# Two of four own token tiles centred on VectorE and scaled on ScalarE, with 12 warm-up products and another order of steps

## The edit

ON_DVE = 2 tiles are normed by VectorE as before. For the other two, VectorE subtracts the mean ahead of the root, and ScalarE multiplies by the root. The warm-up has 12 products in place of 15, and the three texts of steps are in another order (their beginnings are shown; later on, steps such as `own`, `squares`, `max`, `low`, `sub`, `vnorm`, Y and y stand some places earlier or later).

```diff
-WARM_UP = 15
+WARM_UP = 12
+ON_DVE = 2
...
 PE_TEXT
-    xT0 L0 qkv0 qkv1 L1 qkv2 qkv3 L2 L3 L4 xT1 L5 L6 xT2 D0 L7 stackT0 stackT1 D1 stackT2 D2 xT3 stackT3 A0 A1 D3 D4
+    xT0 L0 qkv0 qkv1 L1 qkv2 qkv3 L2 L3 xT1 L4 xT2 L5 L6 L7 D0 stackT0 D1 stackT1 D2 stackT2 xT3 D3 A0 stackT3 A1 D4
...
 ACT_TEXT
-    phi0 wqh xT0 phi1 L0 qkv0 qkv1 phi2 phi3 qkv2 qkv3 L1 L2 rmsS L3 L4 xT1 L5 values L6 xT2 D0 L7 stackT0 stackT1 D1
-    stackT2 D2 xT3 A0 A1 D3 stackT3 D4 xT4 A2 A3 D5 D6 A4 xT5 A5 D7 A6 A7 xT6 A8 D8 D9 yT0 A9 A10 D10 xT7 A11 A12 D11
+    phi0 norm0 wqh xT0 phi1 L0 qkv0 qkv1 phi2 qkv2 qkv3 phi3 L1 L2 rmsS L3 xT1 L4 xT2 L5 L6 L7 values D0 stackT0 D1
+    stackT1 D2 stackT2 xT3 D3 A0 A1 stackT3 D4 xT4 A2 A3 D5 D6 xT5 A4 A5 D7 A6 A7 A8 xT6 D8 D9 yT0 A9 A10 D10 xT7 A11
...
 DVE_TEXT
-    stats0 phi0 norm0 wq xT0 stats1 phi1 stats2 norm1 phi2 diff1 phi3 rmsA norm2 rmsB diff2 rmsC xT1 split0 xT2 stats3
-    split1 norm3 diff3 stats4 stats5 xT3 norm4 diff4 D0 norm5 D1 xT4 diff5 D2 stats6 D3 norm6 xT5 diff6 stats7 D4 D5
+    stats0 centre phi0 norm0 wq xT0 stats1 phi1 stats2 norm1 phi2 diff1 norm2 rmsA diff2 phi3 rmsB stats3 xT1 rmsC
+    split0 xT2 norm3 split1 diff3 stats4 stats5 xT3 D0 norm4 diff4 norm5 D1 diff5 xT4 D2 stats6 D3 xT5 norm6 diff6
...
                 for t in range(TT):
-                    if n == 0:
+                    if n == 0 and t < ON_DVE:
                         pe.wait_ge(norm_out, t + 1)
+                    if n == 0 and t >= ON_DVE:
+                        pe.wait_ge(own_scaled, t - ON_DVE + 1)
...
+            def scale_tokens():
+
+                act.wait_ge(rstd_out, 1)
+                for t in range(ON_DVE, TT):
+                    act.wait_ge(centred, t - ON_DVE + 1)
+                    nc.scalar.activation(xn[:, t, :], xn[:, t, :], ACT.Copy, scale=rstd[:, 0, t:t + 1]).then_inc(own_scaled, 1)
...
+            def centre_tokens():
+
+                dve.wait_ge(aggr_out, TT)
+                for t in range(ON_DVE, TT):
+                    nc.vector.tensor_scalar(xn[:, t, :], x[:, t, :], mean_var[:, 0, t, 0:1], None, ALU.subtract).then_inc(centred, 1)
+
             def normed_tokens():
                 dve.wait_ge(rstd_out, 1)
-                for t in range(TT):
+                for t in range(ON_DVE):
                     nc.vector.tensor_scalar(xn[:, t, :], x[:, t, :], mean_var[:, 0, t, 0:1], rstd[:, 0, t:t + 1],
                                             ALU.subtract, ALU.mult).then_inc(norm_out, 1)
...
                 if n == 1:
-                    dve.wait_ge(norm_out, TT)
+                    dve.wait_ge(norm_out, ON_DVE)
+                    dve.wait_ge(own_scaled, TT - ON_DVE)
```

More of the change, by code:

```diff
@@ L72 @@
 PE_TEXT = """
-    xT0 L0 qkv0 qkv1 L1 qkv2 qkv3 L2 L3 L4 xT1 L5 L6 xT2 D0 L7 stackT0 stackT1 D1 stackT2 D2 xT3 stackT3 A0 A1 D3 D4
[L74 to L77, removed]
+    xT0 L0 qkv0 qkv1 L1 qkv2 qkv3 L2 L3 xT1 L4 xT2 L5 L6 L7 D0 stackT0 D1 stackT1 D2 stackT2 xT3 D3 A0 stackT3 A1 D4
+    A2 A3 xT4 pv0 D5 D6 xT5 A4 A5 pv1 D7 A6 pv2 A7 A8 xT6 D8 D9 pv3 A9 A10 D10 xT7 pv4 A11 A12 D11 D12 pv5 A13 A14 D13
+    D14 D15 pv6 A15 A16 D16 D17 pv7 D18 D19 D20 D21 D22 A17 D23 D24 Y0 D25 D26 slots0 D27 D28 D29 D30 D31 D32 D33 A18
+    A19 y0 pv8 A20 A21 Y1 D34 D35 A22 A23 pv9 D36 D37 maxT D38 D39 D40 maxB pv10 pv11 A24 A25 D41 D42 D43 A26 A27
+    slots1 D44 D45 D46 D47 D48 A28 A29 pv12 y1 pv13 A30 A31 Y2 D49 D50 pv14 pv15 D51 D52 D53 Y3 D54 D55 slots2 C0 y2
     C1 C2 AOT C3 slots3 C4 y3 C5 proj C6 C7
@@ L80 @@
 ACT_TEXT = """
-    phi0 wqh xT0 phi1 L0 qkv0 qkv1 phi2 phi3 qkv2 qkv3 L1 L2 rmsS L3 L4 xT1 L5 values L6 xT2 D0 L7 stackT0 stackT1 D1
-    stackT2 D2 xT3 A0 A1 D3 stackT3 D4 xT4 A2 A3 D5 D6 A4 xT5 A5 D7 A6 A7 xT6 A8 D8 D9 yT0 A9 A10 D10 xT7 A11 A12 D11
-    D12 D13 own A13 A14 D14 D15 A15 A16 D16 D17 disp0 D18 D19 D20 D21 D22 A17 D23 disp1 D24 D25 D26 disp2 D27 D28 D29
-    D30 yT1 D31 D32 A18 A19 A20 squares A21 D33 D34 D35 A22 A23 D36 D37 disp3 D38 D39 D40 A24 A25 D41 D42 D43 A26 A27
-    disp4 D44 D45 D46 D47 yT2 D48 A28 A29 A30 A31 D49 D50 D51 disp5 yT3 D52 D53 D54 comb0 D55 disp6 comb1 disp7 comb2
@@ L86 @@
-    comb3
+    phi0 norm0 wqh xT0 phi1 L0 qkv0 qkv1 phi2 qkv2 qkv3 phi3 L1 L2 rmsS L3 xT1 L4 xT2 L5 L6 L7 values D0 stackT0 D1
+    stackT1 D2 stackT2 xT3 D3 A0 A1 stackT3 D4 xT4 A2 A3 D5 D6 xT5 A4 A5 D7 A6 A7 A8 xT6 D8 D9 yT0 A9 A10 D10 xT7 A11
+    A12 D11 D12 A13 A14 D13 D14 D15 own A15 A16 D16 D17 disp0 D18 D19 D20 D21 D22 A17 D23 disp1 D24 D25 D26 disp2 D27
+    D28 squares D29 D30 D31 yT1 D32 D33 A18 A19 A20 A21 D34 D35 A22 A23 D36 D37 disp3 D38 D39 D40 A24 A25 D41 D42 D43
+    A26 A27 disp4 D44 D45 D46 D47 yT2 D48 A28 A29 A30 A31 D49 disp5 D50 yT3 D51 D52 D53 comb0 D54 D55 disp6 comb1
@@ L87 @@
+    disp7 comb2 comb3
 """
 DVE_TEXT = """
-    stats0 phi0 norm0 wq xT0 stats1 phi1 stats2 norm1 phi2 diff1 phi3 rmsA norm2 rmsB diff2 rmsC xT1 split0 xT2 stats3
-    split1 norm3 diff3 stats4 stats5 xT3 norm4 diff4 D0 norm5 D1 xT4 diff5 D2 stats6 D3 norm6 xT5 diff6 stats7 D4 D5
-    xT6 norm7 diff7 D6 D7 xT7 D8 D9 max1 D10 max2 D11 D12 own max3 D13 D14 max4 D15 max5 D16 D17 D18 D19 D20 D21 max6
-    D22 Y0 low0 low1 max7 D23 D24 slots0 D25 D26 D27 D28 low2 y0 D29 D30 vnorm D31 D32 D33 D34 Y1 D35 D36 D37 maxT
@@ L93 @@
-    low3 D38 maxB sub0 D39 D40 sub1 slots1 D41 D42 D43 D44 D45 D46 D47 y1 low4 Y2 sub2 sub3 D48 D49 D50 D51 low5 D52
-    Y3 D53 D54 D55 slots2 fin y2 low6 AOT low7 slots3 y3 proj out
+    stats0 centre phi0 norm0 wq xT0 stats1 phi1 stats2 norm1 phi2 diff1 norm2 rmsA diff2 phi3 rmsB stats3 xT1 rmsC
+    split0 xT2 norm3 split1 diff3 stats4 stats5 xT3 D0 norm4 diff4 norm5 D1 diff5 xT4 D2 stats6 D3 xT5 norm6 diff6
+    stats7 D4 D5 xT6 norm7 diff7 D6 D7 xT7 D8 max1 D9 D10 D11 D12 max2 D13 max3 max4 D14 own D15 D16 max5 D17 low0 D18
@@ L95 @@
+    D19 D20 D21 D22 Y0 low1 max6 D23 D24 D25 D26 D27 D28 low2 slots0 D29 max7 y0 D30 D31 D32 D33 D34 D35 Y1 D36 D37
+    maxT D38 vnorm maxB D39 low3 D40 D41 sub0 slots1 D42 D43 D44 sub1 D45 y1 D46 D47 low4 D48 Y2 sub2 D49 D50 D51 Y3
+    D52 low5 D53 D54 D55 slots2 fin y2 low6 AOT low7 slots3 sub3 y3 proj out
 """
@@ L208, in program @@
         bank_read, stats_out, aggr_out, norm_out = sem("bank_read"), sem("stats_out"), sem("aggr_out"), sem("norm_out")
-        eps_out = sem("eps_out")
+        eps_out, centred, own_scaled = sem("eps_out"), sem("centred"), sem("own_scaled")
         half_T, first_low = sem("half_T"), sem("first_low")
@@ L623, in _ @@
                     phi_high(n)
+                if name == "norm":
+                    scale_tokens()
                 if name == "wqh":
@@ L875, in _ @@
                     normed_others(n) if n else normed_tokens()
+                if name == "centre":
+                    centre_tokens()
                 if name == "diff":
```

## The program it belongs to

```python
xn = _layernorm(x, axis=-1)              # (x - mean) / sqrt(var + 1e-5)
# attention
qkv = xn @ w_qkv.T                       # q, k rms-normed per head
y = softmax(q k^T * D ** -0.5) v         # then the part of y along v is taken away
attn = y @ w_proj.T
# experts
logits = einsum('bmd,dnp->bmnp', xn, phi)
dispatch = softmax(logits, axis=0)       # over the 8 batch entries
combine = softmax(logits.reshape(b, m, n * p), axis=-1)
slots = einsum('bmd,bmnp->bnpd', xn, dispatch)
ffn = einsum('bnpd,bmnp->bmd', einsum('bnpd,nde->bnpe', slots, W) + b, combine)
return x + attn + ffn
```

## Baseline

| | before |
|---|---|
| median of 3 runs | 167.62 us |
| profiled execution: time / span on its slowest core | 167.56 / 165.8 us |
| TensorE busy | 160.7 us (97%) |
| VectorE busy | 142.2 us (86%) |
| ScalarE busy | 140.4 us (85%) |
| GpSimd busy | 12.6 us (8%) |
| chain that ended last | PE 85%, ACT 7%, DVE 4%, POOL 2% |

### One profiled run, no edit

One profiled execution on the slowest core, in us unless ns is written; L12 is line 12 of the kernel. 1 busy time (PEld: TensorE's weight loads), 2 busy tenths in 40 slices (PEclk: granted clock), 3 DMA queues, 4 the chain that ended last, 5 costly groups with the idle time before them and its releaser, 6 DMA issues.

```text
span 165.8 us, 2867 instructions; the slowest of 8 cores (165.2 to 165.8 us)
## 1 busy us (share of the span) xinstructions
PE 160.7 (97%) x1026; PEld 119.7 (72%) x1026; DVE 142.2 (86%) x247; ACT 140.4 (85%) x160; POOL 12.6 (8%) x19
## 2 busy tenths in 40 slices
PE   6999999999899999999999999999999999999993
PEld 6988887655455558578887658667866858898993
DVE  1799999997998999998997899799899999994314
ACT  3279989999999999999998989989998899999000
POOL 4232003504130000000000000000000000000000
DMA  4894470000007800000000330000001500000002
GB/s 136 258 284 147 113 144 0 0 0 6 0 0 198 302 10 2 0 0 0 0 4 0 121 132 4 0 2 0 4 0 32 221 0 4 0 0 4 2 0 63
DMA packets 5293, 9.09 MB, mean 55 GB/s; under 512 B 416, under 2 KB 3232, under 8 KB 4768
## 3 DMA queue, kind: packets, MB, share of 16 engines
q1 hardware_dynamic: 5280, 8.91, 17.6%
HBM read 8.65 MB, written 0.26 MB: 54 GB/s over the span
## 4 chain that ended last, share of the span: by engine, by line
PE 85%; ACT 7%; DVE 4%; POOL 2%; issue 1%; POOLq 0%; DVEq 0%; ACTq 0%
PE ring L276 15%; PE ring L277 14%; PE ring L278 13%; PE pvb L384 8%; PE ring L461 6%; PE ring L468 4%; PE pvb L461 2%; PE ring L330 2%; PE ring L370 2%; PE bank L416 2%; PE bank L403 2%; PE ring L336 2%; PE bank L404 2%; PE ring L332 2%; PE bank L405 2%; ACT stackT L505 2%
## 5 line engine op out<-in xcount | busy, mean ns | idle before, releaser
L576 ACT ACTIVATE E<-ring 128x1024 f32<-128x1024 f32 x56 | 56.3, 1035 | 3.5 <-PE ring L278 2.9
L767 DVE SCALAR_TENSOR_TENSOR acc<-E,acc 128x1024 f32<-128x1024 f32 x48 | 58.2, 1220 | 1.2 <-ACT E L576 0.5
L276 PE MATMUL ring<-phi_h,xT_h 128*128 128x512 f32 x112 | 46.0, 411 | 0.0
L277 PE MATMUL ring<-phi_l,xT_h 128*128 128x512 f32 x112 | 43.8, 391 | 0.0
L278 PE MATMUL ring<-phi_h,xT_l 128*128 128x512 f32 x112 | 43.8, 391 | 0.0
L569 ACT ACTIVATE probs<-ring 128x1024 f32<-128x1024 f32 x32 | 31.5, 1042 | 1.6 <-PE pvb L384 0.8
L276 PEld LDWEIGHTS ring<-phi_h,xT_h 128*128 128x128 f32 x112 | 21.0, 188 | 10.3 <-ACT E L576 3.8
L278 PEld LDWEIGHTS ring<-phi_h,xT_l 128*128 128x128 f32 x112 | 21.0, 188 | 4.6
L277 PEld LDWEIGHTS ring<-phi_l,xT_h 128*128 128x128 f32 x112 | 21.1, 188 | 3.6
L384 PE MATMUL pvb<-probs,V 128*32 128x512 f32 x128 | 16.6, 601 | 0.0
L927 POOL TENSOR_TENSOR rstd<-rstd,minus_half 128x4 f32<-128x4 f32 x8 | 10.7, 1341 | 33.4 <-DVE rstd L669 33.4
(11 more groups left out here) (127 smaller groups left out, 217.8 us busy)
## 6 DMA issues: line engine op xcount, KB each, us to landing
W_sb<-W SPq DMA_DIRECT2D x4, 1024.0 KB, 6.8
W_sb<-x_rest SPq DMA_DIRECT2D x7, 256.0 KB, 8.7
acc<-phi SPq DMA_DIRECT2D x4, 256.0 KB, 6.4
y<-b SPq DMA_DIRECT2D x4, 256.0 KB, 6.5
x<-x_own SPq DMA_DIRECT2D x1, 256.0 KB, 2.9
out<-x SPq DMA_DIRECT2D x4, 64.0 KB, 1.6
work<-wq_t SPq DMA_DIRECT2D x1, 192.0 KB, 4.1
wp<-wp_t SPq DMA_DIRECT2D x1, 64.0 KB, 8.4
```

The costliest lines, as they stand in the source:

```text
L276: nc.tensor.matmul(dst, st_h, mv_h, start=True, stop=False)
L277: nc.tensor.matmul(dst, st_h, mv_l, start=False, stop=False)
L576: nc.scalar.activation(E[:, d % E_RING, :], src, ACT.Exp).then_inc(ring_read, 1)
L767: nc.vector.scalar_tensor_tensor(out=dst, in0=E[:, d % E_RING, :], scalar=MOST, in1=dst, op0=ALU.min, op1=ALU.add).then_inc(sum_out, 1)
```

## Timing with the edit

The kernel now needs 12.3% more time.

| | before | after |
|---|---|---|
| median | 167.62 and 188.2 us (two executions near each; all from 167.62 to 188.26) | 188.17 us (188.05 to 188.45, 4 executions) |
| ratio after / before, as compared | | 1.1233, 95% interval 1.1185 to 1.1282 |
| profiled execution: time / span on its slowest core | 167.56 / 165.8 us | 188.45 / 186.7 us |
| TensorE busy, slowest core | 160.7 us (97%) | 181.0 us (97%) |
| VectorE / ScalarE busy, slowest core | 142.2 / 140.4 us | 142.6 / 143.6 us |

The ratio needs one remark: it sets executions of the changed kernel in which half of the cores had a lower granted clock (the clock that the throttle let TensorE run at, as a share of full speed) against executions of the kernel before that took 167.62 us, in which, as the profile of such a one shows, no core had.

A forecast was written before the change was run, and what follows sets the result against it. The prediction took the start to be bound by the warm-up, then by the normed tiles, with TensorE, ScalarE and VectorE nearly full afterwards. 167.62 less 0.7 (start) and 0.1 (order) gave 166.8 us, range 165.6 to 168.0 us.

The forecast's parts named there:

- The transposes stand behind the warm-up: At the kernel's start, transposes wait for TensorE's warm-up until 7.95 us, not for tokens; three products fewer end it at 6.66 us.
- the first copy of the tokens starts 0.7 us earlier: At the start, transposes begin near 6.9 instead of 7.79 us, 0.9 us won; less perhaps 0.2 us, 0.7 us are left.
- the tiles then bind: After the shortened warm-up, transposes wait for the normed tiles, two by VectorE at about 6.83 us, two by ScalarE about then.
- The 0.2 us taken off for a lower clock and a later copy of the weights: At the start, transposes perhaps at the lower clock and ScalarE's later weights copy delaying its first token copy: perhaps 0.2 us lost.
- An earlier start passes through to the end: From the first token copy at 8.21 us, three engines are almost full, so an earlier start ends the kernel nearly as much earlier.
- centring on VectorE is free: At the start, centring costs VectorE about 0.55 us, in time where it would wait for the root.
- the 0.8 us of the sum: Whole kernel: the forecast gain, 0.7 us from the earlier start and 0.1 us from the new order of steps.
- a colder start: At the first logits, a gap behind the shorter warm-up leaves TensorE at the lower clock; kernel ends at 168.8 us.
- The new order wins 0.1 us: Where all three engines are full, the new order moves no total of work, may win or lose some tenths; 0.1 us gain.
- The sum starts from 167.62 us: Whole kernel: the forecast took 167.62 us as the time before and subtracted 0.7 and 0.1 us, giving 166.8 us.
- slower by over 2%: Whole kernel: the outcome of a slowdown above 2%, given chance 0.03, beside 0.92 for within 2% and 0.05 for faster.
- the rival: At the first logits, TensorE left at the lower clock by a gap behind the warm-up: 168.8 us; no chance of its own.

## Review

### Why the prediction was wrong

The main cause of the measured 188.17 us is a lower granted clock of TensorE (the clock that the throttle lets it run at), 0.81 in place of 1.0 from about 13 us on, on two of the four pairs of neighbouring cores; it lengthens their spans from 164.7 to 186.5 us, while the cores beside them, at 1.0, needed 0.5 us less than before. It is not work or a wait that the change added: in two later comparisons, on two chips where every execution of the kernel before met the lower clock too, the changed kernel took 188.06 against 188.03 us (ratio 1.0004, 0.9988 to 1.0021) and 188.36 against 188.24 us (ratio 1.001, 0.9996 to 1.0025). The ratio of 1.12 came about since two of four executions of the kernel before took 167.62 us, the time that goes with all cores at 1.0, and none of the four after did.

Point by point:

- *The transposes stand behind the warm-up, which ends 1.29 us earlier with three products fewer, and the first copy of the tokens starts 0.7 us earlier.* On the core that was the slowest before, the transposes began at 6.86 in place of 7.79 us (0.93, said was 0.9) and the copy at 7.48 in place of 8.21 us (0.73). The warm-up there ended only 1.06 us earlier (6.89, said was 6.66 us), and as said the tiles then bind: the weight load of the first transpose waited 0.16 us for VectorE. The 0.2 us taken off for a lower clock and a later copy of the weights had the right size by luck: the first two transposes took 0.59 in place of 0.38 us, mainly since the second waited for its tile, ready at 7.06 and not 6.83 us. On the other cores the step holds less well. Before, on cores 2, 3, 6 and 7, the transposes began within 0.1 us of the first tile (on core 6 at 7.41 us, the tile ready at 7.35), so there the tiles bound already. The own logits started 0.46 us earlier on the mean (7.84 in place of 8.30 us), and 0.2 to 0.35 us earlier in the profiles of three later runs of the new start (8.10, 8.00 and 7.95 us). Cutting the warm-up alone gave 8.00 us, so the split norming bought little or nothing of it.
- *An earlier start passes through to the end, and centring on VectorE is free.* Right where the granted clock is 1.0: from the first own logits to the end it took 157.2 us before and 156.9 us after. The spans of such cores fell by 0.35 to 0.6 us in three comparisons (medians 165.6 to 165.25, 165.7 to 165.1, 165.5 to 164.95), less than the 0.8 us of the sum and without the few cores with a colder start, of which the last point tells.
- *The new order wins 0.1 us.* It won about 0.2 us with the order changed alone, at a clock of 1.0, and cost 0.4 us on cores at the lower clock (186.3 against 185.9), which took back what the start won there (185.65 against 185.9 with the start alone). The whole change left lowered cores at 186.1 and 186.3 us against 185.9 on two chips: once the slowest cores are lowered ones, it wins nothing.
- *The sum starts from 167.62 us.* This is the step that failed. It took for granted that every core keeps the granted clock of 1.00 that the profile of before shows, although the highest of the three times of before was 188.18 us, and it gave 0.03 to slower by over 2%. In all four executions after, two of the four pairs of cores fell to 0.81, and the kernel took 188.05 to 188.45 us. A kernel that runs on eight cores and is timed by the slowest needs all four pairs to keep the clock.
- *The strongest way to the other side was a colder start, 168.8 us.* In the profiled execution after it did not happen: on the core that was the slowest before, the first product of the own logits took 0.36 us and the next 0.28 us (before, 0.35 and 0.28). But it exists. In a profile of the kernel before with 12 products, one core had a gap of 1.23 us ahead of its transposes, then a granted clock of 0.50 for 3 us. Three such microseconds in 167 give a mean clock of 0.99, and on the two chips where cores keep 1.0, 6 of 52 unlowered cores of kernels with 12 products had 0.99 and spans of 167.1 to 167.7 us, none of 240 with 15. That these six had the same cause is likely, but no trace of them was kept. The size of the rival was thus near the mark; it is rare, and it did not make the 188 us.
- *What else the shorter warm-up does* was no term of the prediction. With nothing else changed, 12 products had more lowered pairs per execution than 15: 2.9 against 1.4 of four in the changed kernel (10 and 11 executions, one chip) and 3.8 against 3.0 in the kernel before (12 and 23 executions, another chip). On the second of these chips 20 products in the changed kernel had 0.3 against 3.6 with 12 (6 and 14 executions) and took 169.0 us, the kernel before 188.24 us. All kernels together, with 12 products 66 of 84 pairs on the one chip and 96 of 104 on the other fell to the lower clock, with 15 it was 73 of 168 and 68 of 92, with 20 2 of 24. Since the cut of the warm-up alone gave 46 of 48 pairs, the split norming is not needed for it.

So the change wins about half a microsecond on cores at 1.0, loses 0.2 to 0.4 us on lowered ones, and makes lowered pairs more frequent on two chips. That the lower clock makes the 188 us, and that the length of the warm-up moves the share of lowered pairs on two chips, is shown. That the change makes executions with all cores at 1.0 rarer is not: on these two chips there were 2 of 65 with 15 products and none of 47 with 12. Why the length matters is open: no run told whether it is the moment at which the products of the logits begin, how closely the cores begin together, or something else. On one more chip the clock fell for some 15 us at a time in every kernel, with 12, 15 or 20 products alike in time (177.16, 177.46, 176.96 us). So it is open as well whether the four executions at 188 us of the first comparison come from the change or are chance.

### What to carry to other kernels

When a kernel on all cores is timed by the slowest, look at the span and the granted clock of each core before reading any ratio: 12% here was a clock, and the change itself was 0.5 us the other way on cores at 1.0. When the times of the kernel before already show two groups (167.6 and 188.2 us), a forecast must give the second a chance. Judge a change of the warm-up or of the first microseconds by the share of executions with all cores at the full clock as well as by its own sum: 20 products cost about 1 us more than 12 at the start and gave 169.0 in place of 188 us on one chip, and nothing to speak of on another. The 169.0 us are still above the 167.62 us of the kernel before with all cores at 1.0.

### What the runs showed of the hardware

- The lower granted clock comes to neighbouring cores together (0 and 1, 2 and 3, and so on); often one pair of a die had 0.84 on the mean and the other 1.0. In two executions of the kernel before one core's record read 1.0 beside a neighbour at 0.82, though both spans were about 188 us.
- Beside the levels of 1.2 and 2.4 GHz there was a third between them, 0.81 of the full clock. With it, a product of 128x512 showed 433 in place of 389 ns, and the whole kernel took 186 in place of 165 us on that core.
- With 12 and with 15 warm-up products alike, the fall came between 12.0 and 15.5 us in the profiles of the chips that then stayed at 0.81; the shorter warm-up changed how many pairs fell, and not visibly when.
- Behind a gap of 1.23 us ahead of the transposes one core's granted clock read 0.50 from 9.5 to 12.5 us, and its products of 128x256 took 0.42 in place of 0.28 us.
- One kernel, three times: the kernel before took 167.62 us twice and 188.2 us twice in the first comparison, 187.4 to 188.6 us in 24 of 25 later executions on one chip, and 175.3 to 178.1 us in seven on another.
- In the warm-up the rows had 421 ns for a product at a granted clock of 1.00 and then 275 ns; that step was near 5 us on core 4 after and near 7.2 us on core 5 before. So the rise to the higher level shows in the durations there and not in the granted clock.
